# A second buffer for the first group's masked keys, and another order of the tensor engine's work between two layers

**Profiler page.** The page is one execution under the profiler, slowest core; times in us unless marked ns, Lnnn a source line. Parts: engine busy times, 40 slices in busy tenths (PEclk is TensorE's granted clock), DMA queues, the critical chain, the costliest instruction groups (busy, mean ns, idle before and its releaser), DMA issues.

```text
span 224.6 us, 4876 instructions; the slowest of 8 cores (223.0 to 224.6 us)
## 1 busy us (share of the span) xinstructions
PE 207.7 (92%) x1808; PEld 141.3 (63%) x1808; DVE 137.4 (61%) x296; ACT 124.8 (56%) x247; POOL 107.0 (48%) x161
## 2 busy tenths in 40 slices
PE   6688989899999999989799999999999999988995
PEld 6667656554564453638776766576677776664984
DVE  3677888996987856401745745474747556335561
ACT  2126896685775847875176555654535354535071
POOL 8466089999950005900351053828264462821261
PEclk9999999999999999999999999999999999999999
DMA  5989301010011000000000000625334251600001
GB/s 117 292 263 306 150 3 47 3 46 0 3 47 38 0 4 0 4 0 3 0 0 0 3 0 6 41 12 40 22 29 31 19 41 12 41 7 0 1 3 47
DMA packets 9512, 9.45 MB, mean 42 GB/s; under 512 B 1296, under 2 KB 7440, under 8 KB 9360
## 3 DMA queue, kind: packets, MB, share of 16 engines
q1 hardware_dynamic: 9488, 9.13, 22.7%
HBM read 6.31 MB, written 0.26 MB: 29 GB/s over the span
## 4 chain that ended last, share of the span: by engine, by line
PE 46%; POOL 17%; issue 16%; DVE 4%; ACT 3%; POOLq 0%; ACTq 0%
PE bank L768 7%; PE bank L730 7%; POOL a_probs L606 6%; PE bank L777 6%; POOL a_probs L598 6%; POOL a_probs L590 3%; PE bank L856 3%; PE bank L969 2%; PE bank L1005 1%; PE bank L879 1%; PE bank L980 1%; PE bank L997 1%; PE bank L736 1%; PE bank L718 1%; PE bank L685 1%
## 5 line engine op out<-in xcount | busy, mean ns | idle before, releaser
L1416 DVE TENSOR_REDUCE a_neg_max<-bank 128x1 f32<-128x512 f32 x64 | 41.3, 683 | 8.2 <-PE bank L730 7.8
L1199 ACT ACTIVATE a_probs<-bank 128x512 f32<-128x512 f32 x64 | 35.5, 600 | 15.2 <-PE bank L768 14.0
L1264 ACT ACTIVATE a_probs<-bank 128x1024 f32<-128x1024 f32 (+1 forms) x24 | 22.0, 952 | 20.6 <-PE bank L969 19.9
L590 POOL TENSOR_SCALAR_AFFINE_SELECT a_probs<-a_probs 128x256 f32<-128x256 f32 (+1 forms) x24 | 11.2, 484 | 45.5 <-ACT a_probs L1264 45.5
L561 POOL TENSOR_TENSOR f_rstd<-f_var,minus_half 128x2 f32<-128x2 f32 x8 | 5.5, 706 | 43.7 <-DVE f_var L1460 43.7
L1534 DVE TENSOR_REDUCE a_neg_max<-bank 128x2 f32<-128x768 f32 (+1 forms) x16 | 17.5, 1092 | 8.4 <-PE bank L937 7.9
L980 PE MATMUL bank<-a_probs,x_all 128*64 128x512 f32 (+3 forms) x128 | 20.8, 445 | 0.0
L736 PE MATMUL bank<-a_select 128*128 128x256 f32 x118 | 18.6, 287 | 0.0
L777 PE MATMUL bank<-a_probs,a_v_stack 128*32 128x512 f32 x128 | 17.9, 604 | 0.7 <-ACT a_probs L1199 0.7
L736 PEld LDWEIGHTS bank<-a_select 128*128 128x128 f32 x118 | 16.8, 190 | 1.7 <-ACT a_select L1280 0.8
L1249 ACT ACTIVATE b_q<-bank,later_consts 128x512 fp32r<-128x512 f32 x10 | 6.9, 688 | 14.4 <-PE bank L903 14.3
(11 more groups left out here) (203 smaller groups left out, 514.1 us busy)
## 6 DMA issues: line engine op xcount, KB each, us to landing
x_all<-in_x_all SPq DMA_DIRECT2D x3, 512.0 KB, 10.7
a_probs<-b_recip_den SPq DMA_DIRECT2D x48, 32.0 KB, 3.4
b_raw<-in_wqk_b SPq DMA_DIRECT2D x1, 1024.0 KB, 12.2
wide_consts<-in_wide SPq DMA_DIRECT2D x1, 704.0 KB, 11.9
x_all<-in_x_all SPq DMA_DIRECT2D x2, 256.0 KB, 4.1
fc_q<-in_fc_q SPq DMA_DIRECT2D x2, 256.0 KB, 11.4
b_raw<-in_wv_b SPq DMA_DIRECT2D x1, 512.0 KB, 8.7
b_wo<-in_wo SPq DMA_DIRECT2D x1, 512.0 KB, 9.6
```

The source lines that it names most:

```text
L590: last = nc.gpsimd.affine_select(out=to, in_=to, compare_op=ALU.is_ge, fill=0.0, base=0, pattern=[[0, 4 // len(blocks)], [1, P]], channel_ ...
L1199: nc.scalar.activation(PR[kt][:, p, :], score_bank(n)[:], ACT.Exp, scale=SCALE_A).then_inc(exp_done, 1)
L1264: nc.scalar.activation(to, src, ACT.Exp, scale=SCALE_B).then_inc(b_exp, 1)
L1416: nc.vector.tensor_reduce(NMW[g % 2][:, qt, 32 * p:32 * p + 1], pM[n % 3][:], AX.X, ALU.max, negate=True)\
```

**Old kernel.**

- time before, median of 3 (lowest, highest): 225.88 us (225.77, 226.61)
- the profiled execution, its own time: 226.45 us
- its span (slowest core; all cores 223.0 to 224.6): 224.6 us
- TensorE busy: 207.7 us (92%)
- VectorE, ScalarE, GpSimd busy: 137.4, 124.8, 107.0 us
- granted TensorE clock, every core: 1.000

**Task.**

```python
x = x + _L0_attn_a_ref(_layernorm(x, axis=-1), qkv_w, qkv_b, proj_w, proj_b)   # x: (8, 512, 128)
x = x + _L0_ffn_ref(_layernorm(x, axis=-1), ...)
x = x + _L0_attn_b_ref(_layernorm(x, axis=-1), Wq, Wk, Wv, Wo, bq, bk, bv, bo)
x = x + _L0_ffn_ref(_layernorm(x, axis=-1), ...)

def _L0_ffn_ref(x, ...):
    h = (x - mu) * rsqrt(var + EPS) * ln_gamma + ln_beta
    y = silu(h @ dequant(fc1_q, fc1_scales) + fc1_bias)
    z = y @ dequant(fc2_q, fc2_scales) + fc2_bias
    return x + 0.5 * z
```

**Modification.**

`less(0, 1)` writes to the second `LESS` buffer instead of the first, and its wait on `stack(0, 0)` is left out. `stack(0, 1)` stands ahead of two `tile_statistics` of batch 4. Of the eight `sum_bias`, two move from step `UNITS + 5` to `UNITS + 7`, behind `turn_rows(3)`. Six fillers at `UNITS + 7` become one at `UNITS + 8`. Behind the loop, `project_out(1)` stands ahead of the whole of `fc2(0, 0)`, and eight fillers become four.

```diff
-        BIAS = {UNITS + 3: range(0, 3), UNITS + 5: range(3, NP)}
-        FILL = {UNITS + 7: 6}
+        BIAS = {UNITS + 3: range(0, 3), UNITS + 5: range(3, 6), UNITS + 7: range(6, NP)}
+        FILL = {UNITS + 8: 1}
...
+        def less_set(u, qk):
+
+            return qk if u == 0 else SET[u]
...
-            fc2(0, 0, range(0, 2))
             project_out(1)
-            fc2(0, 0, range(2, FT))
-            keep_busy(8, pS[0])
+            fc2(0, 0)
+            keep_busy(4, pS[0])
             turn_h(0, 1)
...
             def less(u, qk):
                 act.wait_ge(sel_done, 2 * u + qk + 1)
-                wait(act, stacked, 2 * u if qk == 0 else 2 * u + 1)
+                if u > 0:
+                    act.wait_ge(stacked, 2 * u + qk)
                 bias = first("ones_k") if qk else 0.0
-                nc.scalar.activation(LESS[SET[u]].bitcast(F32R), pSel[u][qk][:], ACT.Identity,
+                nc.scalar.activation(LESS[less_set(u, qk)].bitcast(F32R), pSel[u][qk][:], ACT.Identity,
...
-                nc.vector.tensor_tensor((QS, KS)[qk][u][:], pSel[u][qk][:], LESS[SET[u]], ALU.add).then_inc(stacked, 1)
+                nc.vector.tensor_tensor((QS, KS)[qk][u][:], pSel[u][qk][:], LESS[less_set(u, qk)], ALU.add).then_inc(stacked, 1)
...
             stack(0, 0)
+            stack(0, 1)
             for t in range(TT // 2, TT):
                 tile_statistics(4, t)
-            stack(0, 1)
             batch_variance(4)
```

**Outcome.** The edit saved 0.69% of the run time.

| | before | after |
|---|---|---|
| median (lowest), 20 runs each | 225.99 us (225.34) | 224.44 us (223.88) |
| ratio to before, 95% interval | | 0.9931 (0.9909 to 0.9954) |
| the profiled execution, its own time | 226.45 us | 225.33 us |
| span of its slowest core | 224.6 us | 223.6 us |
| spans' median, cores 0 to 3 and 4 to 7 | 223.7, 223.6 us | 222.2, 221.6 us |

The account below looks back on a forecast made before the run. It took TensorE's queue ahead of project_out(1) to bound the transition: 1.65 us less there, 1.55 kept, plus 0 to 0.1 at the start. 225.88 - 1.6 = 224.3 us, range 223.6 to 225.2.

Parts of the forecast that it names:

- the bias products: Ahead of project_out(1): six records (0.79 us) before the row turns and four (0.52 us) behind, instead of ten (1.31 us) before.
- The queue: Transition, 103.40 to 107.35 us: the chain is nothing but TensorE work, though ScalarE's copy of the row turns ended at 105.45.
- The size: Transition: project_out(1) ends at about 105.70 us instead of 107.35, 1.65 us less.
- The single filler: Transition, behind the row turns: one filler of 0.15 us, where six took 0.91 us.
- What follows the projection: Behind project_out(1): x_final(0,0) ends at about 108.1 us, just when the root comes (108.02); 1.55 us kept.
- The start: First unit's keys: b_k comes 0.75 us earlier, but ten fillers run until the first maximum product; gain 0 to 0.1 us.
- The way to the other side: Transition's tail: fewer fillers halve the granted clock, 2.8 us of TensorE work doubles, about 227.1 us; chance of slower 0.05.

**Why the prediction was right.**

The main cause of the 0.69%: TensorE reaches the output projection of the second unit 1.48 us earlier, because work that the projection doesn't need no longer stands ahead of it in TensorE's order: eight records of the second matrix (0.89 us) and five fillers (0.79 us), less 0.19 us that the bias products cost more in two groups. With the transition's edits alone the kernel took 224.55 us, a ratio of 0.9940 to before (0.9920 to 0.9959); with the start's alone 226.10 us, 1.0003 (0.9984 to 1.0022).

- The time. The prediction said 224.3 us (223.6 to 225.2); 224.44 us was measured.
- The queue. It said that the stretch from the output turns to the projection was nothing but TensorE's queue, while ScalarE's copy of the turned rows had ended at 105.45 us and the projection began at 106.89. Right: the projection ahead of the second matrix alone gave 0.89 us in the trace (225.14 us), and the bias products and fillers ahead of it alone 0.57 us (225.24 us). It also saw what the move of two bias products is for, an earlier copy: this ended 2.31 us behind the first output turn instead of 2.75, and 0.12 us before the projection's first weight load (105.47 and 105.59 us). How much this move is worth by itself was not run.
- The size. It counted 1.65 us at the projection, and 1.48 came. The mis-sized terms are the bias products: cut in two groups, they were scaled down from the 1.31 us of the one group of ten records, to 0.79 us for six and 0.52 us for four. The chain after shows 0.86 and 0.64 us. Each of the three groups took 0.12 us more than its weight loads, and the loads themselves are 1.26 us in two groups and 1.19 in one: 1.31 us with loads of 1.19, 0.86 with 0.74, 0.64 with 0.52. The single filler took 0.12 us instead of 0.15. In all that is 0.16 us of the 0.17.
- What follows the projection. It said that x_final, held by the second matrix that now runs behind, would end just with the root, and took off 0.1 us for it. It ended 0.07 us before the root and cost nothing. The two small misses nearly cancel: 1.55 counted, 1.48 kept up to the second attention and to the end of the span.
- The start. It said that keys ready 0.75 us earlier would give 0 to 0.1 us, because ten fillers end just when the first maximum begins. Right, and for that reason, though the keys came 0.94 us earlier and not 0.75 (their addition ended 0.10 us ahead of the next unit's turn, before 0.84 us behind it). With the start's edits alone the first maximum came 1.57 us behind the turn, as before. With four fillers instead of ten as well it came 0.86 us behind, and the kernel took 225.11 us, a ratio of 0.9946 (0.9924 to 0.9968). With four fillers alone, without the start's edits, nothing was gained (0.9995): then ScalarE's copy of the keys ended last.
- The way to the other side. Fewer fillers could have cost TensorE's clock. The granted clock stayed 1.00, the 2.4 GHz level, through the whole transition, though TensorE was busy for only 3.25 of the 4 us from 107 to 111. The Trainium skill (TensorE: Matmul & The Clock Gate, Part 1) says that the clock follows how busy the engine has been, with half rate as the idle state. The trace agrees in so far as the clock stayed full while TensorE went on working; in this stretch no run showed the other state.
- One word was loose. Where the prediction says "ten bias products", "eight products of the second matrix" and "16 second-matrix products" it counts records of the trace. A product of full fp32 operands leaves two records: the code has five bias products where the trace has ten records, and eight second-matrix products where it has 16. The durations, and so the sum, don't change. The Trainium skill (FP8 and Floating Point Precision, TensorE Precision Notes) says that true fp32 takes four passes through the array; the trace agrees in so far as eight such products of 128x128 took 1.87 us of weight loads, 0.23 us each in two records, and a filler of twice the columns in fp32r took one record and 0.12 us: nearly four times the time for a column.

The busy times on the page after, in stretches around the transition:

```profile
103.00:107.00 4.00, 3.93 (x88) 3.63 (x88) 1.45 (x5) 1.85 (x6) 0.00 (x0) 1.00 0.02 4
107.00:111.00 4.00, 3.25 (x28) 3.04 (x28) 3.27 (x17) 1.02 (x2) 2.10 (x3) 1.00 0.00 0
```

The columns are those of the busy times by stretch of before: length, PE, PEld, DVE, ACT, POOL, granted clock, DMA. From 103 to 107 us TensorE is nearly as full (3.93 us) as it was from 104 to 108 before (4.00 us); what changed is which work stands first in it.

**What to carry to other kernels.**

Where a serial chain crosses a busy engine that works in order, compare the time at which each instruction's inputs were ready with the time at which it began; what the queue holds in between is the gain that a new order can have, and in this kernel it came off one for one (0.89, 0.57 and together 1.47 us), and it can do so only until the next input is late. Filler work is part of that queue and counts as busy time. At the start of this kernel an earlier input in front of fillers gave nothing by itself (ratio 1.0003), and fewer fillers gave nothing while the input was late (0.9995); both together gave 0.9946. Test the two together.

**What the runs showed of the hardware.**

A single core can have a lower clock for a few microseconds at the start and be over 1 us longer than its neighbours. In the profiled execution of the kernel after, TensorE of core 2 was busy for only 0.10 us from 8 to 10 us; from 12 to 14 us it was busy throughout, at a granted clock of 0.50, the lower level, 1.2 GHz:

```profile
8.00:10.00 2.00, 0.10 (x1) 0.13 (x2) 1.79 (x11) 0.00 (x0) 1.04 (x1) 1.00 0.95 289
12.00:14.00 2.00, 2.00 (x13) 0.94 (x12) 1.33 (x10) 0.69 (x2) 1.90 (x4) 0.50 1.03 301
```

It lies ahead of all that the change touches. Two more of the 64 profiled cores show it, both from 16 us on: with the start's edits alone core 2 was busy for 0.11 us from 14 to 16 us, and its clock was 0.63 in the 2 us behind; with the transition's edits alone core 3 was busy for 0.21 us there, and its clock was 0.50. So each time TensorE had nearly stood still before. That alone doesn't decide it: core 1 with the transition's edits alone was busy for 0.00 us from 8 to 10 us, and core 2 of the kernel before for 0.31 us, and both kept 1.00. What else decides it, the pace of the inputs' transfers for one, wasn't tried.

Such a core sets the time of its run. Of 23 runs of the kernel before six have one, with a mean clock of 0.992 over the whole run; they took 226.75 to 227.52 us, where the median of the others is 225.84 us.
